# The last store of a pairwise bilinear kernel, issued as two transfers of 120 and of 8 rows

**Profiler page.** The page is one execution under the profiler, slowest core; times in us unless marked ns, Lnnn a source line. Parts: engine busy times, 40 slices in busy tenths (PEclk is TensorE's granted clock), DMA queues, the critical chain, the costliest instruction groups (busy, mean ns, idle before and its releaser), DMA issues.

```text
span 122.7 us, 1280 instructions; the slowest of 8 cores (120.6 to 122.7 us)
## 1 busy us (share of the span) xinstructions
PE 79.4 (65%) x440; PEld 40.7 (33%) x440; DVE 78.3 (64%) x156; ACT 10.6 (9%) x17; POOL 0.7 (1%) x6
## 2 busy tenths in 40 slices
PE   0001289799998989889899999999998840000000
PEld 0000045344444535445354464554554400000000
DVE  0000016779899898989999999999999990000000
ACT  4000100110110101101011010110110000000000
POOL 2000000000000000000000000000000000000000
PEclk9999999999999999999999999999999998555555
DMA  2989999999999969998899999996969999999995
GB/s 34 311 270 308 342 331 321 338 322 438 383 347 352 318 238 380 398 347 323 334 349 352 362 380 365 347 349 225 401 243 414 370 360 349 349 354 352 344 360 228
DMA packets 6261, 40.77 MB, mean 332 GB/s; under 512 B 624, under 2 KB 624, under 8 KB 6256
## 3 DMA queue, kind: packets, MB, share of 16 engines
q1 hardware_dynamic: 6256, 40.70, 92.2%
HBM read 8.19 MB, written 32.51 MB: 332 GB/s over the span
## 4 chain that ended last, share of the span: by engine, by line
DVE 31%; PE 30%; DMA 10%; issue 9%; SPq 1%; ACT 1%; DVEq 0%
PE slot L203 24%; DVE stage L252 24%; DMA x_sb<-x 10%; DVE stage L243 7%; PE turn_bank L187 5%; ACT xT L169 1%; SPq L129 1%; SPq L125 0%; DVEq L235 0%
## 5 line engine op out<-in xcount | busy, mean ns | idle before, releaser
L203 PE MATMUL slot<-w_raw,xT 64*128 64x448 f32 (+12 forms) x376 | 70.2, 491 | 7.1 <-DVE stage L252 4.0
L252 DVE TENSOR_TENSOR stage<-slot,x_sb 128x448 f32<-128x448 f32 (+12 forms) x124 | 52.9, 484 | 20.2 <-PE slot L203 19.7
L203 PEld LDWEIGHTS slot<-w_raw,xT 64*128 64x128 f32 x376 | 33.9, 191 | 37.0 <-issue 15.3
L243 DVE TENSOR_TENSOR stage<-slot,x_sb 128x960 f32<-128x960 f32 (+7 forms) x32 | 29.4, 919 | 2.8 <-PE slot L203 2.6
L187 PE MATMUL turn_bank<-ident,x_sb 128*128 128x128 f32 x64 | 11.2, 296 | 13.6 <-DMA x_sb<-x 13.6
L169 ACT COPY xT<-turn_bank 128x512 f32<-128x512 f32 x16 | 9.4, 585 | 80.6 <-PE turn_bank L187 80.6
L187 PEld LDWEIGHTS turn_bank<-ident,x_sb 128*128 128x128 f32 x64 | 6.9, 145 | 21.6 <-issue 16.5
L169 ACT ACT_TABLE_LOAD x1 | 1.3, 1283 | 0.7 <-PEq L300 0.7
L155 POOL TENSOR_SCALAR_AFFINE_SELECT ident<-ident 128x128 f32<-128x128 f32 x1 | 0.3, 292 | 0.2 <-POOL ident L153 0.2
L153 POOL MEMSET ident<- 128x128 f32 x1 | 0.2, 204 | 0.3 <-POOLq L300 0.3
L300 POOL MEMSET const-bfloat16-1.0<- 128x1 bf16 x1 | 0.1, 101 | 0.0
## 6 DMA issues: line engine op xcount, KB each, us to landing
out<-stage SPq DMA_DIRECT2D x32, 992.0 KB, 5.8
x_sb<-x SPq DMA_DIRECT2D x4, 1008.0 KB, 13.2
w_raw<-w SPq DMA_DIRECT2D x1, 2976.0 KB, 24.7
w_raw<-w SPq DMA_DIRECT2D x2, 496.0 KB, 7.0
```

What stands on the lines that cost most here:

```text
L203: nc.tensor.matmul(slot[number % SLOTS][:, half * BANK:half * BANK + (q - p) * E], stacked[half * D:(half + 1) * D, g, s % 2, :], w_raw[ha ...
L243: done = nc.vector.tensor_tensor(bass.AP(out_a.tensor, out_a.offset, [out_a.ap[0], ((b - a) * E, 2), (E, n), (1, E)]), slot[number % SLOTS ...
L252: done = nc.vector.tensor_tensor(stage[:, s % STAGES, a * E:(a + q - p) * E].rearrange("b (p e) -> b p e", e=E), slot[number % SLOTS][:, h ...
```

**Starting point.**

| | before |
|---|---|
| time, median of 3 (lowest to highest) | 124.23 us (123.67 to 125.19) |
| profiled execution: span of the slowest core (all 8 cores) | 122.7 us (120.6 to 122.7) |
| VectorE busy | 78.3 us, 64% of the span |
| TensorE matmul busy | 79.4 us, 65% |
| DMA over the span | 40.77 MB, mean 332 GB/s |
| store, issue to landing | 992 KB, 5.8 us (median of 32) |

**Computes.**

```python
# x: (2048, 32, 64) f32, W: (496, 64, 64) f32; 496 pairs i < j of 32 fields
i_idx, j_idx = jnp.triu_indices(32, k=1)
v_i = x[:, i_idx, :]
v_j = x[:, j_idx, :]
proj = jnp.einsum('bpd,pde->bpe', v_i, W)
return proj * v_j            # (2048, 496, 64) f32
```

**Modification.** The last of the 32 stores is issued as two transfers, of rows 0 to 119 and of rows 120 to 127, on the same queue and one after the other. The second has a semaphore of its own, and the program waits for it too at its end.

```diff
@@ -42,6 +42,8 @@
     XT_PAIRS = 5
     STAGES = 16
     IN_FLIGHT = 2
+    ENGINE_ROWS = ROWS // 16
+    MOST_ROWS = ROWS - ENGINE_ROWS
     FIRST_WS = 2
     W_COLS, CHUNK_COLS = w.shape[2], out.shape[2]
 
@@ -119,6 +121,7 @@
         products_ready = [sem(f"products_ready{half}") for half in range(2)]
         unit_done = sem("unit_done")
         stored = [sem(f"stored{r}") for r in range(STAGES)]
+        last_rows_stored = sem("last_rows_stored")
 
         def sync_program(sp):
             def load_x(t):
@@ -142,11 +145,19 @@
                     f = s - IN_FLIGHT
                     sp.wait_ge(stored[f % STAGES], 16 * (f // STAGES + 1))
                 sp.wait_ge(unit_done, UNITS * (s + 1))
-                sp.dma_start(out_v[c, t, :, :], stage[:, s % STAGES, :]).then_inc(stored[s % STAGES], 16)
+                if s < STEPS - 1:
+                    sp.dma_start(out_v[c, t, :, :], stage[:, s % STAGES, :]).then_inc(stored[s % STAGES], 16)
+                else:
+
+                    sp.dma_start(out_v[c, t, 0:MOST_ROWS, :],
+                                 stage[0:MOST_ROWS, s % STAGES, :]).then_inc(stored[s % STAGES], 16)
+                    sp.dma_start(out_v[c, t, MOST_ROWS:ROWS, :],
+                                 stage[MOST_ROWS:ROWS, s % STAGES, :]).then_inc(last_rows_stored, 16)
 
 
             for s in range(STEPS - IN_FLIGHT, STEPS):
                 sp.wait_ge(stored[s % STAGES], 16 * (s // STAGES + 1))
+            sp.wait_ge(last_rows_stored, 16)
 
         def gpsimd_program(pool):
 
```

**Forecast.** The prediction took the kernel to be bound by its stores at the end. With the second issue hidden and engine balance weighed at -0.1 us, it forecast 124.1 us, range 123.2 to 125.0.

**After the run.** Change in run time: +1.1%.

With the change the kernel takes 125.74 us (125.54 to 125.87, median of 6) against 124.34 us before (123.67 to 125.19, median of 6): 1.4 us more, ratio 1.011 with a 95% interval of 1.0083 to 1.0138. The range that was forecast ended at 125.0 us.

A forecast was written before the change was run, and what follows sets the result against it.

The forecast's parts named there:

- What bounds the end: After VectorE's last instruction at 102 us: sixteen full DMA engines drain staged stores until about 121 us at 348 to 369 GB/s.
- The second issue, estimated at 0.4 us: On SyncE, at the last store: some 0.4 us more, hidden because the store before still drains for 2.9 us.
- How many engines: In the last store: 120 rows go as 8 to each of fifteen engines, 8 rows as one to each of eight.
- Eight or nine rows for an engine, about 0.3 us each: In the last store: eight engines hold nine rows, one holds none, and each row takes about 0.3 us.
- The ninth row, +0.3 us: At the end: if the straggler is an engine with nine rows, the end comes 0.3 us later.
- The gain from the straggler: At the end: if the engine left without rows is the late one, the end comes about 0.5 us sooner.
- the weighing of a gain against a loss: At the end: 0.5 us sooner or 0.3 us later, by which engine is the straggler, weighed as -0.1 us.
- The strongest other way: In the last store: 120 rows on eight engines, 15 each, give 126.3 us; on four, 30 each, about 131 us.

**Why the prediction was wrong.**

The prediction was 124.1 us, no change, with a range of 123.2 to 125.0. The kernel took 125.74 us against 124.34, 1.4 us more.

The main cause: with its rows given to fifteen engines, the 120-row transfer moves each row more slowly. A packet of one row (7,936 bytes) took 341 ns on average in the last store before and 443 ns after, the 90th percentile rose from 382 to 621 ns and the largest from 484 to 885 ns. Summed over 16 engines that is 2.73 us before and 3.54 us after, +0.8 us, and from the start of the last store's first issue to the end of the span the cores took 0.9 us longer on average. With the 120 rows stored alone the kernel was 0.85 of the 1.4 us slower already; the 8 rows sent behind them make up the rest, some 0.5 us.

Why the rows are slow: it hangs on which rows are sent together, and not on a row itself. The same 128 rows took 341 ns each on average as one transfer, 516 ns as 64 and 64, 527 ns as eight pieces of 16 neighbouring rows and 414 ns as eight pieces of every eighth, there with engines often idle. For pieces of 16 rows the runs show that the rows read from SBUF (the on-chip memory that the stage buffers lie in) make the difference: 754 ns at the median for the first packets with neighbouring rows, 383 ns with every eighth. Why some rows read together are slow isn't shown. For the 120 rows the same is inferred from packets that are stretched alike (90th percentile 621 ns, as against 622 ns with the last store in two pieces of 64 rows); no trace shows which rows an engine got.

- **What bounds the end.** That the stores drain alone behind VectorE's last instruction, with the DMA engines full, was right. The last microsecond ran faster than the 348 to 369 GB/s that were given for the whole stretch (436 GB/s from 120 to 121 us), and the last store is about a seventh of what drains behind VectorE, not a thirty-second. So whatever the last store gains or loses is on the path that sets the end.
- **The second issue, estimated at 0.4 us, is hidden behind the store before.** Right. It took 0.29 us on the slowest core while the store before still drained. With the last store split into two halves of its columns, each of all 128 rows, the kernel took 123.79 us against 123.82: a second transfer of all rows is free.
- **How many engines.** Right: fifteen for the 120 rows and eight for the 8 rows, by the count of short packets, read as one for each engine and transfer: 631 against 624 before, and 623 with the 120 rows alone.
- **"Eight or nine rows for an engine, about 0.3 us each" is the step that failed.** It counted rows for each engine and kept the price of a row; that a row could cost more was priced at nothing. With the 120 rows alone, and the other 8 not stored, no engine has more than before and the kernel still took 125.05 us against 124.20. With the last store sent as 64 and 64 rows every engine has 8 again, and it took 125.23 us against 124.20; over two microseconds its packets took 0.64 us. The price of a row hangs on which rows are sent with it. With pieces of 16 neighbouring rows the first packets took 754 ns at the median and up to 1,184 ns. With 16 rows taken from every eighth partition (a partition is a row of SBUF, and holds one row of the tile), and written to the same place in the output, they took 383 and 621 ns.
- **The ninth row, +0.3 us.** A cost was expected here if the late engine was one with nine rows, and there is one: the 8 rows add some 0.5 us to the end (5.6 us without them and 6.0 us with them, from the first issue of the last store to the end of the span).
- **The gain from the straggler** (0.5 us, if the engine left without rows was the late one) didn't show. On all eight cores one engine has its last packet more than 3.5 us before the last one does; that is taken for the one without rows: of the sixteen increments of the 120-row transfer's semaphore one comes 5.0 to 5.3 us before the last. The last engine ends 5.6 to 5.8 us after the start of the last store's first issue, against 4.2 to 4.8 us before. So the weighing of a gain against a loss, which came to -0.1 us, left out what moved the time.
- **The strongest other way** (the 120 rows on eight engines or four, 126.3 or 131 us) had the right sign and the wrong mechanism. It laid a slower end on fewer engines with more rows each; it was fifteen engines, as expected, and each row slower.

The time, which is that of the slowest core, rose by more than the mean of the cores (spans 121.9 us before and 122.8 after). The slowest core lies 1.5 us over the mean of its eight in the runs with the change, against 0.8 us before. The profiled executions show most of it. Before, a core whose last store comes late ends it fast: core 6, the slowest, issued it at 117.95 us and took 4.7 us from there to its end, and wrote 397 and 436 GB/s from 119 to 121 us. Core 7 issued it at 115.11 us and took 5.5 us. Windows of core 7 before (stretch, length, busy of five engines, clock, DMA share, GB/s):

```profile
116.00:117.00 1.00, 0.00 (x0) 0.00 (x0) 0.00 (x0) 0.00 (x0) 0.00 (x0) 0.50 0.98 333
117.00:118.00 1.00, 0.00 (x0) 0.00 (x0) 0.00 (x0) 0.00 (x0) 0.00 (x0) 0.50 1.01 357
```

The six others lie between, and the later the issue the shorter the end on all but one of them. With the change every core takes 5.9 to 6.2 us, early or late. So the slowest core loses 1.3 us behind its last issue (4.7 to 6.1 us) and the earliest 0.4 us: slow packets take from the late cores the fast end that they had. Why a late core drains faster before isn't shown. The 120 rows alone and 64 + 64 rows leave the slowest core far from the mean too (1.2 us each).

**What to carry to other kernels.**

Here a store of all 128 partitions ran with packets of 341 ns on average. With the parts of its rows tried here (120, 64 and 16) they took 414 to 527 ns, even when every engine got the same number. Loads were not tried. If a store must be split, split it by columns (along the free dimension), into pieces of all 128 rows (two halves took 123.79 us against 123.82), and not so thin that the rows get short (a piece with rows of 496 bytes cost 0.6 us here). To see the difference, put the DMA share beside the rate: with packets of one size, a full share at a falling rate says that each packet is slow, and a falling share that the engines have too little to do.

**What the runs showed of the hardware.**

- At a full DMA share one core's engines wrote between 190 GB/s (64 + 64 rows) and 436 GB/s (128 rows), with the same size of packet.
- The time from the last packet to the end of the span isn't fixed: 0.34 to 0.37 us on every core with the change, 0.5 to 0.9 us before, and up to 1.7 us with packets of 496 bytes. The last packet of the records isn't the end of a transfer.
- In the kernel before, the core whose last store was issued last (117.95 us) drained it at 397 to 436 GB/s at a full DMA share, and the one whose last store was issued first (115.11 us) ran at 333 to 357 GB/s.
- Eight issues of 16-row pieces took SyncE 4.2 to 4.3 us with neighbouring partitions and 5.2 to 5.3 us with every eighth, over the eight cores, against 0.33 us for one issue of 128 rows.
